# Two layer norms between the stages: variance by token on partitions, spread back by a product of ones with a diagonal

### Which function is being tuned?

```python
def _layernorm(x, axis=-1, eps=1e-05):
    m = jnp.mean(x, axis=axis, keepdims=True)
    v = jnp.var(x, axis=axis, keepdims=True)
    return (x - m) / jnp.sqrt(v + eps)

x = _layernorm(x + mamba(x))      # norm "mamba" of the kernel, changed here
x = _layernorm(x + ffn0(x))       # norm "net0" of the kernel, changed here
x = _layernorm(x + delta(x))
x = _layernorm(x + ffn1(x))
```

### What was edited?

The variance product takes the squares as the stationary operand, 128 tokens at a time, and one column of 1/256 as the moving one, so that a tile's 512 variances land as 128 partitions by 4 columns. Root and reciprocal run on 128x4. VectorE multiplies the identity by the 4 columns to a 128x512 diagonal (4 blocks), TensorE multiplies it by a matrix of ones into a third pair of PSUM banks, and VectorE instead of GpSimd multiplies the centred tile by that. GpSimd only fills the matrix of ones.

```diff
--- before.py
+++ after.py
@@ -99,35 +99,55 @@
 
 def layernorm(nc, k, banks, r, x, part):
 
-    G = r.shape[2] // W
+    G, Q = r.shape[2] // W, W // P
     with ExitStack() as ctx:
         sb = lambda n, s: ctx.enter_context(nc.sbuf_tensor(f"{part}_{n}", s, F32))
         d = sb("ln_d", [P, 3, KT, W])
         sq = sb("ln_sq", [P, 2, KT, W])
-        std = sb("ln_std", [P, 2, W])
-        inv = sb("ln_inv", [P, 2, W])
-        with stage(nc, "mean_ready", "centred", "squared", "var_ready", "std_ready", "inv_ready",
-                   "written") as (block, mean_ready, centred, squared, var_ready, std_ready,
-                                  inv_ready, written):
+        std = sb("ln_std", [P, 2, Q])
+        inv = sb("ln_inv", [P, 2, Q])
+        diag = sb("ln_diag", [P, 2, W])
+        full = sb("ln_ones", [P, P])
+        with stage(nc, "filled", "mean_ready", "centred", "squared", "var_ready", "std_ready", "inv_ready", "diag_ready",
+                   "spread", "written") as (block, filled, mean_ready, centred, squared, var_ready, std_ready, inv_ready,
+                                            diag_ready, spread, written):
             @block.tensor
             def _(pe):
-                for g in range(G + 1):
+                def mean(g):
+
+                    if g >= 2:
+                        pe.wait_ge(centred, g - 1)
+                    for c in range(KT):
+                        mm = pe.matmul(banks[g % 2][:, :], k.mean_of[:, :], r[:, c, g * W:(g + 1) * W], start=c == 0, stop=c == KT - 1)
+                    mm.then_inc(mean_ready, 1)
+
+                def variance(g):
+
+                    pe.wait_ge(squared, g + 1)
+                    if g >= 2:
+                        pe.wait_ge(std_ready, g - 1)
+                    for q in range(Q):
+                        for c in range(KT):
+                            mm = pe.matmul(banks[2 + g % 2][:, q:q + 1], sq[:, g % 2, c, q * P:(q + 1) * P], k.mean_of[:, 0:1],
+                                           start=c == 0, stop=c == KT - 1)
+                    mm.then_inc(var_ready, 1)
+
+                def replicate(g):
+
+                    if g == 0:
+                        pe.wait_ge(filled, 1)
+                    pe.wait_ge(diag_ready, g + 1)
+                    if g >= 2:
+                        pe.wait_ge(written, g - 1)
+                    pe.matmul(banks[4 + g % 2][:, :], full[:, :], diag[:, g % 2, :], start=True, stop=True).then_inc(spread, 1)
+
+                for g in range(G + 2):
                     if g < G:
-                        if g >= 2:
-                            pe.wait_ge(centred, g - 1)
-                        for c in range(KT):
-                            mm = pe.matmul(banks[g % 2][:, :], k.mean_of[:, :],
-                                           r[:, c, g * W:(g + 1) * W], start=c == 0, stop=c == KT - 1)
-                        mm.then_inc(mean_ready, 1)
-                    if g >= 1:
-                        v = g - 1
-                        pe.wait_ge(squared, v + 1)
-                        if v >= 2:
-                            pe.wait_ge(std_ready, v - 1)
-                        for c in range(KT):
-                            mm = pe.matmul(banks[2 + v % 2][:, :], k.mean_of[:, :], sq[:, v % 2, c, :],
-                                           start=c == 0, stop=c == KT - 1)
-                        mm.then_inc(var_ready, 1)
+                        mean(g)
+                    if 1 <= g <= G:
+                        variance(g - 1)
+                    if g >= 2:
+                        replicate(g - 2)
 
             @block.scalar
             def _(act):
@@ -139,31 +159,48 @@
                     act.wait_ge(var_ready, g + 1)
                     if g >= 2:
                         act.wait_ge(inv_ready, g - 1)
-                    act.activation(std[:, g % 2, :], banks[2 + g % 2][:, :], ACT.Sqrt,
+                    act.activation(std[:, g % 2, :], banks[2 + g % 2][:, 0:Q], ACT.Sqrt,
                                    bias=k.eps5[:, :]).then_inc(std_ready, 1)
 
             @block.vector
             def _(dve):
-                for g in range(G + 1):
+                def centre(g):
+
+                    dve.wait_ge(mean_ready, g + 1)
+                    if g >= 3:
+                        dve.wait_ge(written, g - 2)
+                    dve.tensor_tensor(d[:, g % 3, :, :], r[:, :, g * W:(g + 1) * W],
+                                      mid(banks[g % 2][:, :], KT), ALU.subtract).then_inc(centred, 1)
+
+                def invert(g):
+
+                    dve.wait_ge(std_ready, g + 1)
+                    if g >= 2:
+                        dve.wait_ge(diag_ready, g - 1)
+                    dve.reciprocal(inv[:, g % 2, :], std[:, g % 2, :]).then_inc(inv_ready, 1)
+                    dve.wait_ge(inv_ready, g + 1)
+                    if g >= 2:
+                        dve.wait_ge(spread, g - 1)
+                    dve.tensor_tensor(diag[:, g % 2, :].rearrange("p (q t) -> p q t", q=Q), mid(k.ident[:, :], Q),
+                                      last(inv[:, g % 2, :], P), ALU.mult).then_inc(diag_ready, 1)
+
+                def write(g):
+
+                    dve.wait_ge(spread, g + 1)
+                    dve.tensor_tensor(x[:, :, g * W:(g + 1) * W], d[:, g % 3, :, :], mid(banks[4 + g % 2][:, :], KT),
+                                      ALU.mult).then_inc(written, 1)
+
+                for g in range(G + 2):
                     if g < G:
-                        dve.wait_ge(mean_ready, g + 1)
-                        if g >= 3:
-                            dve.wait_ge(written, g - 2)
-                        dve.tensor_tensor(d[:, g % 3, :, :], r[:, :, g * W:(g + 1) * W],
-                                          mid(banks[g % 2][:, :], KT), ALU.subtract).then_inc(centred, 1)
-                    if g >= 1:
-                        v = g - 1
-                        dve.wait_ge(std_ready, v + 1)
-                        if v >= 2:
-                            dve.wait_ge(written, v - 1)
-                        dve.reciprocal(inv[:, v % 2, :], std[:, v % 2, :]).then_inc(inv_ready, 1)
+                        centre(g)
+                    if 1 <= g <= G:
+                        invert(g - 1)
+                    if g >= 2:
+                        write(g - 2)
 
             @block.gpsimd
             def _(pool):
-                for g in range(G):
-                    pool.wait_ge(inv_ready, g + 1)
-                    pool.tensor_tensor(x[:, :, g * W:(g + 1) * W], d[:, g % 3, :, :],
-                                       mid(inv[:, g % 2, :], KT), ALU.mult).then_inc(written, 1)
+                pool.memset(full[:, :], 1.0).then_inc(filled, 1)
 
 
 def ffn(nc, k, banks, x, part, weights):
```

### What did one profiled run look like?

How to read it: one execution, slowest core, us unless ns; L and a number is a source line. 1 busy time by engine, 2 the same in 40 slices (tenths; PEclk the granted TensorE clock), 3 DMA queues, 4 the chain that set the end, 5 groups by cost and what they waited for, 6 DMA issues and landing times. The chain is left out here.

```text
span 2797.6 us, 50301 instructions
## 1 busy us (share of the span) xinstructions
PE 2553.6 (91%) x18018; PEld 1770.0 (63%) x18018; DVE 1810.9 (65%) x3628; ACT 1513.1 (54%) x3303; POOL 1636.9 (59%) x3447
## 2 busy tenths in 40 slices
PE   6898866799999999999999999999999999997797
PEld 3454643577777777777776777777777777765343
DVE  5674544677777777777677777777777776763233
ACT  4451424466666666666565666666666655652222
POOL 0681433666667666666666666676666666663101
PEclk9998978899999999999999999999999999999899
DMA  1000001111121111111111112111111111110000
GB/s 63 1 1 31 1 15 42 50 43 54 42 70 50 54 58 42 50 43 50 43 50 43 54 39 61 55 54 63 45 50 43 50 43 50 43 54 5 31 8 23
DMA packets 99158, 116.22 MB, mean 42 GB/s; under 512 B 74592, under 2 KB 77536, under 8 KB 90464
## 3 DMA queue, kind: packets, MB, share of 16 engines
q1 hardware_dynamic: 98336, 112.75, 13.0%
q10 hardware_dynamic: 576, 0.26, 0.0%
HBM read 101.20 MB, written 2.88 MB: 37 GB/s over the span
## 5 line engine op out<-in xcount | busy, mean ns | idle before, releaser
L1435 PE MATMUL psum<-x,d_w 128*128 128x512 f32 x1024 | 495.9, 609 | 27.2 <-DVE d_cv L1866 12.5
L1388 POOL TENSOR_TENSOR d_inv<-d_inv,d_prod 128x126 f32<-128x126 f32 (+22 forms) x992 | 364.5, 367 | 77.7
L1384 POOL TENSOR_TENSOR d_prod<-d_inv,d_blk 128x126 f32<-128x126 f32 (+22 forms) x992 | 349.5, 352 | 77.6 <-DVE d_blk L1955 2.3
L1435 PEld LDWEIGHTS psum<-x,d_w 128*128 128x128 f32 x1024 | 188.9, 195 | 173.8 <-issue 136.7
L1697 ACT ACTIVATE d_Und<-psum,d_sc 128x128 f32<-128x128 f32 x448 | 139.7, 364 | 281.3 <-PE psum L1485 281.3
L1901 DVE SCALAR_TENSOR_TENSOR d_rest<-psum,d_mine,d_V 128x128 f32<-128x128 f32 x448 | 136.1, 346 | 206.8 <-PE psum L1544 206.6
L1444 PE MATMUL psum<-d_wz,x 128*128 128x256 f32 x1024 | 268.1, 384 | 0.1
L1866 DVE SCALAR_TENSOR_TENSOR d_cv<-psum,d_taps,d_cv 128x1023 f32<-128x1023 f32 (+2 forms) x192 | 243.6, 1269 | 19.7 <-ACT d_cv L1728 18.4
L1475 PE MATMUL psum<-d_yq,d_wo 128*128 128x512 f32 x520 | 244.4, 603 | 0.8 <-ACT d_yq L1683 0.8
L1913 DVE SCALAR_TENSOR_TENSOR d_S<-d_S,d_mine,psum 128x128 f32<-128x128 f32 x384 | 115.9, 344 | 189.7 <-PE psum L1499 189.7
L1689 ACT ACTIVATE d_z<-psum 128x256 f32<-128x256 f32 x256 | 97.7, 381 | 201.5 <-PE psum L1444 199.9
(11 more groups left out here) (288 smaller groups left out, 5956.2 us busy)
## 6 DMA issues: line engine op xcount, KB each, us to landing
d_G<-rows SPq DMA_DIRECT2D x32, 1024.0 KB, 5.2
d_qe<-rows SPq DMA_DIRECT2D x32, 1024.0 KB, 4.7
d_w<-in_w_heads SPq DMA_DIRECT2D x17, 512.0 KB, 3.7
d_inv<-seed SPq DMA_DIRECT2D x32, 256.0 KB, 2.6
d_TT<-d_TTc SPq DMA_DIRECT2D x128, 64.0 KB, 2.3
d_wz<-in_w_gates SPq DMA_DIRECT2D x16, 256.0 KB, 3.3
d_wo<-in_w_out SPq DMA_DIRECT2D x16, 256.0 KB, 2.6
x<-in_x SPq DMA_DIRECT2D x2, 1024.0 KB, 6.1
```

The costliest lines, as they stand in the source:

```text
L1384: pool.tensor_tensor(prod, T[:, 0:m, j:j + 1].to_broadcast([P, m, w]), mid(A[:, j, j + 1:], m), ALU.mult).then_inc(solve_step, 1)
L1388: pool.tensor_tensor(T[:, 0:m, j + 1:], T[:, 0:m, j + 1:], prod, ALU.add).then_inc(solve_step, 1)
L1435: mm = pe.matmul(wide[:, j * W:(j + 1) * W], t.w[:, kt, w * P:(w + 1) * P], x[:, kt, b * L + j * W:b * L + (j + 1) * W], start=kt == 0, st ...
```

### How long did it take before?

| | us |
|---|---|
| median of 3 runs | 2802.44 |
| lowest, highest | 2797.96, 2803.11 |
| the profiled execution's own time | 2799.3 |
| its span | 2797.6 |
| PE busy | 2553.6 (91%) |
| DVE busy | 1810.9 (65%) |
| ACT busy | 1513.1 (54%) |
| POOL busy | 1636.9 (59%) |

### Faster or slower?

New time over old: 0.9978, so close to no change.

| | before | changed |
|---|---|---|
| median, us (19 runs each) | 2802.30 | 2796.19 |
| lowest, highest | 2797.96, 2805.36 | 2791.28, 2800.12 |
| the profiled execution's own time | 2799.3 | 2796.59 |
| its span | 2797.6 | 2794.9 |

The ratio to the kernel before is 0.9978, with a 95% interval of 0.9971 to 0.9984: some 6 us faster. The runs of the changed kernel lie further apart than those of the kernel before, 8.8 us against 7.4.

What follows compares the result with a forecast made beforehand. VectorE bound the norms before, and TensorE becomes the limit after the change. A gain of 3.7 us per norm and 1.7 us more in the second, together put at about 8.5 us, gave 2794 us, range 2788.5 to 2799.5.

Steps and rivals of the forecast that it cites:

- The durations: Single instructions per tile: reciprocal about 0.17 us, diagonal 0.69, product on VectorE 1.19, 16 narrow variance products about 1.85.
- The steady pace: Time per tile within a norm: TensorE's mean 1.8, variance 1.9 and spread 0.9 make 4.6 us, hardly moved.
- the tail: Last square root to norm's end: 6.5 us falls to about 3.85; with an earlier root, 3.7 us gained per norm.
- the clock of the second norm: Last variance of the second norm, before at half clock after an idle TensorE: a busier one may save 1.7 us.
- the one on the clock: TensorE in the norms: narrow variance about 1.85 us per tile, an estimate; a busier TensorE may keep its clock.
- The way to the slower side: Clock falls to 1.2 GHz in the narrow stream, doubling every variance, mean and spread behind: about 2820 us; slower 0.05.

### Why was the prediction right in direction and too large in size?

The prediction gave 2794 us, a gain of some 8.5; measured were 2796.19 us, a gain of 6.11 or 0.22%. It called anything within 0.2% a tie, and the measured interval, 0.9971 to 0.9984, reaches into that.

**Main cause: the width of the reciprocal.** A reciprocal of 128x512 numbers, all rows equal, took 3346 ns per tile of 512 tokens on VectorE; one of 128x4 takes 178 ns. With only that shortened, the other inverses constant (so that the norm is not computed) and nothing else of the change made, the kernel took 2794.12 us against 2805.71 before on the same chip, ratio 0.9960 (0.9944 to 0.9975); the whole change has 0.9978 (0.9971 to 0.9984). With only the product moved from GpSimd to VectorE it took 2811.39 us, ratio 1.0018. So the gain comes from the reciprocal. The move costs time beside the wide reciprocal; beside the short one it makes the two norms 1.96 us shorter, which the whole time (2794.72 us) does not show.

**The sum.** The lengths of the two norms in the traces, added, show where the time went:

| kernel | first + second norm, us | difference to the line above |
|---|---|---|
| before | 27.63 + 27.59 = 55.22 | |
| reciprocal of 128x4 alone, norm not computed | 22.84 + 21.22 = 44.06 | -11.16 |
| product on VectorE as well, norm not computed | 21.67 + 20.43 = 42.10 | -1.96 |
| all of the change, but 128 equal columns in the variance's moving operand | 23.45 + 22.09 = 45.54 | +3.44 |
| the changed kernel: one column in the variance | 26.06 + 22.83 = 48.89 | +3.35 |

The last line is 6.33 us below the first. The net behind the first norm gave 0.82 of it back, since its TensorE work ran at the lower clock for 6.0 us instead of 4.1. The medians agree with the size of the norms' gain, 2802.30 less 2796.19 being 6.11 us, but so close an agreement is luck: the two executions traced differ by 2.71 us, and in another execution of the changed kernel the two norms took 26.29 + 29.15 = 55.44 us, no gain at all, and the time was 2802.49 us.

**What held.** The durations: reciprocal 0.17 us predicted, 0.178 measured; diagonal 0.69 and 0.691; product 1.19 and 1.22; 16 narrow products 1.85 and 1.84 at the full clock. The steady pace was said hardly to move: from the second to the third variance of the first norm it is 4.37 us (278.69 to 283.06), and was 4.61 before (278.51 to 283.12). The gain was put in the tail, at 3.7 us per norm; at the full clock, with 128 columns, the two norms are 4.18 and 5.50 us shorter. From the last square root to the end of the last product 6.49 us passed before and 3.64 with 128 columns (predicted 6.5 and 3.85), but 4.84 in the changed kernel's first norm. The terms of the prediction's sum, twice 3.7 and 1.7 for the clock of the second norm, make 9.1 us and not the 8.5 that it wrote.

**The step that failed** is the one on the clock. The prediction took the narrow products at 2.4 GHz throughout, and said that a busier TensorE may keep its clock and so save another 1.7 us in the second norm. TensorE was busier, 7.37 of 7.50 us, and lost its clock all the same: in the first norm the last variance took 3.33 us instead of 1.84, and in a second execution 3.57. In the second norm of one execution it fell only behind the last variance, and that variance took 1.95 us against 3.65 before, as the prediction had it; in the other execution it fell already behind the first tile's variance. So the first norm gained 1.57 us and not 3.7, and the second 4.76 and not 5.4. The way to the slower side that the prediction named, half the clock during the narrow stream, was real in part; it was priced as if it took every tile behind, 2820 us, and the sum held nothing for a part of it.

**What shows that it is the narrow stream.** With 128 equal columns instead of one, the same 16 instructions per tile and the same weight loads, the granted clock stayed at 1.00 up to the last spread of both norms in both executions profiled (beyond the first mean of the first norm, which starts at the lower one in every kernel here). The first norm took 23.45 and 23.59 us, where the changed kernel took 26.06 and 26.29, and the kernel 2791.31 us where the changed one took 2794.06 on the same chip. The kernel before, whose variance streams 512 columns, kept 1.00 over 10.00 us of its first norm with TensorE busy for only 7.19.

The Trainium skill (TensorE: Matmul & The Clock Gate, Part 1: The HAM clock gate) says that the gate goes by how busy TensorE has been recently. Here the measurement decides: what the profile counts as busy did not hold the clock, 7.37 of 7.50 us ahead of the fall. The same section of the Trainium skill says that the number of slow products varies from run to run of one kernel. These traces agree: the changed kernel's second norm took 22.83 us in one execution and 29.15 in another.

**What stays open.** The stretch behind the second norm, with the same code in every kernel, took between 2401.67 and 2410.89 us in eight traces. That is as large as the effects measured here. Some of it goes with the clock: TensorE was busy at the lower one for some 70 us of the shortest and 86 of the longest; the rest was not taken apart. At the start of the net behind the first norm the work at the lower clock took from 3.9 to 6.0 us in the eight traces, and the net's length less half of that is 69.3 to 69.4 us in all; what sets it is not shown (5.3 us with the reciprocal alone shortened). Numbers of columns other than 1 and 128 were not tried in this product. With one column two executions were traced; the fastest of all, 2791.23 us, is as short as those with 128 columns, so how often the clock falls is not known.

### What carries over to other kernels?

A value that is the same on all partitions is better made once per token: here a reciprocal of 128x4 and a spread by a product of ones with a diagonal cost less than a reciprocal of 128x512, as the tail of a stage shows most. When a wide product is turned into many narrow ones, read the granted clock behind them and not only TensorE's busy time; if it falls, try streaming more columns than are needed, which here (128 for one) cost 0.1 us per tile and saved 3.35 us over the two norms traced first. Judge a change of a few microseconds by the lengths of its own stretches, since the same code elsewhere moved by more from trace to trace.

### What did the runs show of the hardware?

- With one-column products in its stream TensorE's granted clock fell from 1.00 to 0.50 (2.4 to 1.2 GHz) while the profile shows it 98% busy (7.37 of 7.50 us), in all four norms traced; with 128-column products and the same weight loads it stayed at 1.00 in all four from the first variance on.
- At the full clock, 16 products of 128x128 weights with one column took 1.84 us and with 128 columns 1.95 us, so the columns hardly counted; the weight loads were busy for 1.75 us of either, 0.117 us each for the 15 counted.
- VectorE's reciprocal took 3346 ns for 512 columns where a product of two tensors took 691: nearly five times as long for each column.
